# The first three steps of a decoder layer's pipeline written out in an order of their own on every engine

### What does this kernel compute?

```python
# three blocks, each x + f(layernorm(x))
def attn(x):                         # 32 heads, query latent 12, key/value latent 4
    C_q, C_kv = x @ Wq_d + bq_d, x @ Wkv_d + bkv_d
    q = (C_q @ W_qk + b_qk).reshape(b, s, 32, 4)
    scores = einsum('bqhd,bkd->bhqk', q, C_kv) / sqrt(4)
    V = (C_kv @ Wv_u + bv_u).reshape(b, s, 32, 16)
    return einsum('bhqk,bkhd->bqhd', softmax(scores), V).reshape(b, s, 512) @ Wo + bo
def xattn(up, down):                 # C = 64 channels, 512 columns against 128
    q, k, v = Wq @ up, Wk @ down, Wv @ down
    return Wskip @ up + v @ softmax(q.T @ k / sqrt(64)).T
def ffn(x):                          # 8 LoRA branches of rank 16
    h = einsum('bsd,nrd->nbsr', x, lora_A)
    return x @ W.T + bias + einsum('nbsr,nor->bso', h, lora_B * (2 * lora_weights)[:, None, None])
```

### What does the change do?

Steps 0 to 2 are no longer run by the loop: each engine has a function `early()` that lists their work, with the preparation of the weights between it. The loads of the cross-attention weights go from SyncE to ScalarE's queue (4 instead of 7), `lora_B` comes in one load instead of four and is put in order by a GpSimd copy, and the load of the FFN weight is issued behind that of pair 2's rows. The residual adds `cvec` to rows of `x` that are loaded a second time, in phase 2 instead of phase 1, so the load of a pair's rows waits no longer for it. The rows of `lora_A` and of the FFN weight are centred before they are summed (statistics on VectorE, minus the mean on GpSimd, the addition on ScalarE); `ffn_mean` and `ffn_center` are gone. The bias product takes four 32-row parts and one folding product. The phases' functions are otherwise moved unchanged.

```diff
 # SyncE
-            (bo; seven loads of xwq, xwk, xwv, xws; lw; four of lb; la; fw; fbias, in this order)
+            sp.dma_start(lw[:], ...).then_inc(s["ld_lora"], 16)
+            sp.dma_start(lb[:].rearrange("p n c r -> p n (c r)"),
+                         io["L0_ffn_lora_B"].rearrange("n (p c) r -> p n (c r)", c=DC)).then_inc(s["ld_lora"], 16)
+            sp.dma_start(la[:], io["L0_ffn_lora_A"].rearrange("n r d -> (n r) d")).then_inc(s["ld_lora"], 16)
             def p0_load(n, u):
                 sp.wait_ge(s["xn"], done(n, u, 2))
-                sp.wait_ge(s["x0b"], done(n, u, 2))
+            def p2_load(n, u):                    # in a step: behind p0_load, ahead of p1_out
+                if has(n, u, 2):
+                    sp.wait_ge(s["x1"], done(n, u, 2))
+                sp.dma_start(x0b[u][:], x_d[bass.ds((n * 2 + u) * P, P), :]).then_inc(ld_r[u], 16)
+            def early():
+                p0_load(1, 0)
+                sp.dma_start(fw[:], io["L0_ffn_W"].rearrange("(c p) n -> p c n", p=P)).then_inc(s["ld_fw"], 16)
+                p1_out(0, 0); p1_in(0, 0)
+                sp.dma_start(bo[:], ...); p2_load(0, 0); sp.dma_start(fbias[:], ...)
+                p1_out(0, 1); p2_out(0, 0); p1_in(0, 1); p2_in(0, 0)
 # GpSimd
+            def lora_rows():
+                pool.wait_ge(s["ld_lora"], 16 * 3)
+                nc.gpsimd.tensor_copy(lbc[:], lb[:].rearrange("p n c r -> p c n r")).then_inc(s["lbc"], 1)
+            def row_mean(j):
+                pool.wait_ge(s["wmv"], 1 + j)
+                nc.gpsimd.tensor_tensor(wneg[:, j:j + 1], wmv[:, j, 0:1], minus1[:], ALU.mult).then_inc(s["wneg"], 1)
-                    nc.gpsimd.tensor_tensor(x0b[u][:], xin[u][:], cvec[:], ALU.add)     # p1_residual
+                nc.gpsimd.tensor_tensor(x0b[u][:], x0b[u][:], cvec[:], ALU.add)         # p2_residual
+            def early():
+                p0_rstd(0, 0); up_weights(); masks(); p0_rstd(0, 1); p1_q(0, 0); p1_values(0, 0)
+                p0_rstd(1, 0); lora_rows()
+                for j in range(1 + DC):
+                    row_mean(j)
+                p1_q(0, 1); p1_values(0, 1); p2_split(0, 0); p2_residual(0, 0)
 # ScalarE
+            for tile, name in ((xwk, "Wk"), (xwv, "Wv"), (xws, "Wskip")):
+                act.dma_start(tile[:], io[f"L0_xattn_{name}"].rearrange("a (k b) -> a k b", k=1).broadcast_to([CD, 2, CD]))
+            def center(j):
+                rows = la if j == 0 else fw[:, j - 1]
+                act.wait_ge(s["wneg"], 1 + j)
+                nc.scalar.activation(rows[:], rows[:], ACT.Identity, bias=wneg[:, j:j + 1]).then_inc(s["wc"], 1)
+            def early():
+                p0_xT(0, 0); value_weights(); p1_lat(0, 0); cross_weights(); p1_qT(0, 0); p1_c(0, 0)
+                p0_xT(0, 1); out_weights(); p1_lat(0, 1)
+                for j in range(3):
+                    center(j)
+                out_bias(); p1_qT(0, 1); p1_c(0, 1); lora_coef()
+                for j in range(3, 1 + DC):
+                    center(j)
+                p0_xT(1, 0); p2_max(0, 0)
+                for k in range(3):
+                    ffn_weights(k)
 # VectorE
-                    nc.vector.tensor_tensor(weff[:, k], weff[:, k], M[3][:], ALU.subtract)   # ffn_center
+            def row_stats(j):
+                (waits for ld_lora at j = 0, for ld_fw at j = 1)
+                rows = la if j == 0 else fw[:, j - 1]
+                nc.vector.bn_stats(wst[:, j], rows[:]).then_inc(s["wst"], 1)
+                dve.wait_ge(s["wst"], 1 + j)
+                nc.vector.bn_aggr(wmv[:, j], wst[:, j]).then_inc(s["wmv"], 1)
+            def early():
+                p0_norm(0, 0); halves(); p0_xn(0, 0); p0_norm(0, 1); value_weights(); p0_xn(0, 1)
+                p1_qc(0, 0); p0_norm(1, 0); row_stats(0); p0_xn(1, 0)
+                for j in range(1, 1 + DC):
+                    row_stats(j)
+                p1_qc(0, 1); p2_max(0, 0, 1); p2_max(0, 0, 0); lora_b(); out_bias(); p2_max(0, 1, 1)
 # TensorE
-                    ins = mm(M[2][:], bvT[:, c:c + 1].broadcast_to([P, P]), wo[:, c], start=(c == 0), stop=(c == DC - 1))
+                    ins = mm(M[2][32 * c:32 * c + 32, :], bvT[:, c:c + 1].broadcast_to([P, 32]), wo[:, c], start=True, stop=True)
+                mm(M[1][:], fold[:], cvec4[:], start=True, stop=True).then_inc(s["cvec_ps"], 1)   # out_bias
-                    ins = mm(M[3][:], meanw[:], weff[:, k], start=(k == 0), stop=(k == DC - 1))      # ffn_mean
             def ffn_weights(k):
-                pe.wait_ge(s["lbT"], 1)
+                if k == 0:
+                    pe.wait_ge(s["lbT"], 1)
+                    pe.wait_ge(s["wc"], 1 + DC)
+                elif k == 1:
+                    pe.wait_ge(s["cvec"], 1)
+            def early():
+                p0_xT(0, 0); value_weights(); p1_lat(0, 0); p1_qc(0, 0); cross_weights()
+                out_weights(0); p1_cT(0, 0); out_weights(1); out_weights(2); p0_xT(0, 1); out_weights(3)
+                p1_lat(0, 1); out_bias_parts(); p1_qc(0, 1); p2_scores(0, 0, 1); p2_scores(0, 0, 0)
+                p1_cT(0, 1); lora_b(); out_bias(); p0_xT(1, 0); p2_maxT(0, 0)
+                for k in range(3):
+                    ffn_weights(k)
+                p2_scores(0, 1, 1)      # the ordinary steps begin at step 3; ffn_weights(3) is in its p2_maxT
```

More of the change, by code:

```diff
@@ L178, in decoder @@
         ld_x = [sem(f"s_xin{u}") for u in range(2)]
+        ld_r = [sem(f"s_xres{u}") for u in range(2)]
         ld_c = [sem(f"s_cin{u}") for u in range(2)]
@@ L188, in decoder, with run @@
         FIRST = PHASES + 2
-        def run(eng, step, prepare):
+        EARLY = 3
+        def run(eng, step):
             def pairs(i):
                 return [(i - k) // 2 if 0 <= i - k < PAIRS else None for k in range(PHASES)]
-            for i in range(FIRST):
-                if i in prepare:
-                    prepare[i]()
+            for i in range(EARLY, FIRST):
                 step(i % 2, pairs(i))
@@ L244, in _ @@
[L244 to L248, removed]
@@ new lines, in p2_out, with p2_in @@
+            def p2_out(n, u):
+                sp.wait_ge(s["mx0T"], done(n, u))
+                sp.nop(nofuse=True)
+                sp.dma_start(m_scr[u], mx0T[u][:]).then_inc(m_out[u], 16)
+            def p2_in(n, u):
+                sp.wait_ge(m_out[u], nth(n, 1))
+                sp.nop(nofuse=True)
+                for b in range(2):
+                    sp.dma_start(qst[u][64 * b + KROWS:64 * b + KALL, :],
+                                 m_scr[u].rearrange("(b a h) q -> b a (h q)", b=2, a=NPART)[b]).then_inc(m_in[u], 16)
@@ new lines, in p1_out, with p1_in @@
+            def p1_out(n, u):
+                if has(n, u, 2):
+                    sp.wait_ge(q_in[u], nth(n - 1, 6))
+                    sp.nop(nofuse=True)
+                sp.wait_ge(s["qpart"], done(n, u))
+                sp.nop(nofuse=True)
+                sp.dma_start(q_scr[u].rearrange("k p q -> p k q"),
+                             qpart[u][:].rearrange("p b a q -> p (b a) q")).then_inc(q_out[u], 16)
+            def p1_in(n, u):
+                sp.wait_ge(q_out[u], nth(n, 1))
+                sp.nop(nofuse=True)
+                if has(n, u, 2):
+                    sp.wait_ge(s["b0_0"], done(n, u, 2))
+                    sp.nop(nofuse=True)
+                for b in range(2):
+                    rows = q_scr[u][NPART * b:NPART * (b + 1)].rearrange("a (j h) q -> (a j) (h q)", j=LAT)
+                    for part in range(NPART):
+                        r0 = 64 * b + part * NPART * LAT
+                        sp.dma_start(qst[u][r0:r0 + NPART * LAT, :], rows).then_inc(q_in[u], 16)
@@ new lines, in p5_rstd, with p5_bias @@
+            def p5_rstd(n, u):
+                if has(n, u, 1):
+                    pool.wait_ge(s["y"], done(n, u, 1))
+                rstd(ve3[:], mv3[:, 1:2], rs3[:], "mv3", "ve3", "rs3", n, u)
+            def p5_bias(n, u):
+                if not has(n, u, 1):
+                    pool.wait_ge(s["ld_fb"], 16)
+                pool.wait_ge(s["x2s"], done(n, u))
+                if has(n, u, 1):
+                    pool.wait_ge(s["y"], done(n, u, 1))
+                nc.gpsimd.tensor_tensor(x2b[:], x2s[:], fbias[:], ALU.add).then_inc(s["x2b"], 1)
@@ new lines, in p5_y_halves @@
+            def p5_y_halves(n, u):
+                dve.wait_ge(s["rs3"], done(n, u))
+                dve.wait_ge(s["x2b"], done(n, u))
+                dve.wait_ge(y_out[u], nth(n - 1, 1))
+                for k in range(2):
+                    cols, at = half_of(k)
+                    dve.wait_ge(s["ffn_half"], k + 1)
+                    dve.nop(nofuse=True)
+                    nc.vector.scalar_tensor_tensor(y[u][:, cols], W[1][:, at], rs3[:], x2b[:, cols],
+                                                   ALU.mult, ALU.add).then_inc(s["y_half"], 1)
@@ new lines, in p0_xT, with p1_lat @@
+            def p0_xT(n, u):
+                pe.wait_ge(s["xn"], done(n, u))
```

(173 more changed lines are left out.)

973 lines of the change are left out of this document (408 added, 565 removed).

### Where does the old version spend its time?

The page is one execution under the profiler, slowest core; times in us unless marked ns, Lnnn a source line. Parts: engine busy times, 40 slices in busy tenths (PEclk is TensorE's granted clock), DMA queues, the critical chain, the costliest instruction groups (busy, mean ns, idle before and its releaser), DMA issues.

```text
span 316.4 us, 7895 instructions
## 1 busy us (share of the span) xinstructions
PE 278.9 (88%) x2599; PEld 171.4 (54%) x2599; DVE 195.7 (62%) x420; ACT 152.8 (48%) x366; POOL 123.1 (39%) x334
## 2 busy tenths in 40 slices
PE   0497486797989999999999999999999998989775
PEld 0253364354747475656566565756565656454554
DVE  4405343435868586868686868677777767555532
ACT  1220134442565656556565747474746555554410
POOL 5303312330535353636263727363626252312302
PEclk9999589767999999999999999999999999999998
DMA  4861402021131313131313122222223211000000
GB/s 125 187 200 39 106 6 62 16 56 32 44 91 44 90 44 90 45 91 44 91 46 85 53 77 57 74 57 74 63 67 76 65 42 59 16 33 35 0 33 34
DMA packets 31338, 20.16 MB, mean 64 GB/s; under 512 B 22329, under 2 KB 24686, under 8 KB 31314
## 3 DMA queue, kind: packets, MB, share of 16 engines
q1 hardware_dynamic: 28706, 18.27, 21.2%
q10 hardware_dynamic: 2608, 1.58, 1.7%
HBM read 13.68 MB, written 6.16 MB: 63 GB/s over the span
## 4 chain that ended last, share of the span: by engine, by line
PE 72%; issue 9%; DVE 8%; POOL 4%; ACT 3%; DMA 2%; SPq 1%; ACTq 0%; POOLq 0%; DVEq 0%
PE bank L1184 17%; PE wide L1132 6%; PE bank L1111 5%; PE bank L1080 5%; PE bank L1155 4%; PE wide L1167 4%; PE wide L1143 4%; PE wide L1062 4%; PE bank L985 3%; PE bank L1087 2%; PE wide L1033 2%; PE bank L1177 2%; PE bank L1101 2%; DMA xin<-in_x 2%; ACT p L596 2%
## 5 line engine op out<-in xcount | busy, mean ns | idle before, releaser
L1184 PE MATMUL bank<-weff,x2T 128*128 128x512 f32 x120 | 60.9, 612 | 0.8 <-ACT x2s L649 0.8
L769 DVE TENSOR_REDUCE mx<-wide 128x16 f32<-128x1024 f32 x32 | 39.0, 1220 | 18.2 <-PE wide L1033 18.2
L596 ACT ACTIVATE p<-wide,zero 128x1024 f32<-128x1024 f32 x32 | 35.9, 1121 | 17.1 <-PE wide L1062 17.1
L383 POOL TENSOR_TENSOR ve<-mv,epsc 128x1 f32<-128x1 f32 x32 | 6.1, 190 | 95.8 <-DVE mv L812 95.8
L624 ACT ACTIVATE ex<-wide,nmx 128x128 f32<-128x128 f32 x128 | 34.6, 380 | 3.0 <-POOL nmx L458 2.7
L634 ACT ACTIVATE x1c<-x,nmean 128x512 f32<-128x512 f32 x16 | 11.6, 723 | 41.2 <-POOL nmean L451 41.2
L1184 PEld LDWEIGHTS bank<-weff,x2T 128*128 128x128 f32 x120 | 19.4, 190 | 21.2 <-issue 19.9
L805 DVE TENSOR_TENSOR x<-bank,x0b 128x512 f32<-128x512 f32 x16 | 11.1, 692 | 26.0 <-PE bank L1111 26.0
L399 POOL TENSOR_TENSOR x0b<-xin,cvec 128x512 f32<-128x512 f32 x16 | 20.3, 1269 | 13.4 <-DVE cvec L718 13.4
L471 POOL TENSOR_TENSOR x2b<-x2s,fbias 128x512 f32<-128x512 f32 x16 | 20.4, 1272 | 8.4 <-ACT x2s L649 8.4
L985 PE MATMUL bank<-identf,xn 128*128 128x128 f32 x64 | 12.5, 327 | 12.6 <-DVE xn L746 12.6
(11 more groups left out here) (147 smaller groups left out, 556.7 us busy)
## 6 DMA issues: line engine op xcount, KB each, us to landing
qst<-q_scr SPq DMA_DIRECT2D x96, 48.0 KB
out_y<-y SPq DMA_DIRECT2D x15, 256.0 KB, 2.0
xin<-in_x SPq DMA_DIRECT2D x14, 256.0 KB, 2.7
q_scr<-qpart SPq DMA_DIRECT2D x16, 96.0 KB, 2.0
wo<-in_L_attn_Wo SPq DMA_DIRECT2D x1, 1024.0 KB, 5.1
fw<-in_L_ffn_W SPq DMA_DIRECT2D x1, 1024.0 KB
cin<-in_ctx ACTq DMA_DIRECT2D x16, 64.0 KB, 2.0
xin<-in_x ACTq DMA_DIRECT2D x2, 256.0 KB, 2.9
```

Of the source, the lines that this page charges most:

```text
L596: nc.scalar.activation(p0[:, cols], W[k][:], ACT.Exp, bias=zero[:], scale=float(LAT) ** -0.5).then_inc(s[f"e0_{k}"], 1)
L769: nc.vector.tensor_reduce(mx0[u][:, :, half], W[k][:].rearrange("p (b h c) -> p b h c", b=2, c=S), AX_X, ALU.max)\
L1184: ins = mm(M[3][:, 0:D], x2T[u][:, c, :], weff[:, c], start=(c == 0), stop=(c == DC - 1))
```

### How fast was the old version?

| | |
|---|---|
| median of 3 runs | 315.72 us (315.41 to 316.52) |
| the profiled execution's own time | 318.25 us |
| its span | 316.4 us |
| busy share PE, DVE, ACT, POOL | 88%, 62%, 48%, 39% |
| mean granted TensorE clock | 0.957 of full speed |
| chain that ended last | PE 72%, issue 9%, DVE 8%, POOL 4% |
| queries' store to DRAM, median to landing | 2.0 us |
| load of a pair's rows, median to landing | 2.7 us |

### What did the forecast say?

The prediction saw the gain in the fill, where TensorE waits, and in the second step behind; from about 85 us TensorE rarely rests. 315.7 - 11 - 4.5 = 300 us, plus 1 us for new waits: 301 us, range 295 to 309.

### What happened to the run time?

The edit saved 4.8% of the run time.

The kernel after takes 301.27 us (median of 4 runs, 299.24 to 301.45), beside 316.12 us for the kernel before (315.41 to 317.92): a ratio of 0.952, 95% interval 0.947 to 0.956, faster. The profiled execution has a span of 299.6 us.

What follows compares the result with a forecast made beforehand.

Steps and rivals of the forecast that it cites:

- 11 us up to pair 0's first exact scores: In the fill: first exact scores at about 33.5 us, 11 us earlier than 44.59; TensorE's own work keeps it from more.
- 4.5 us for the mean product: Second step behind the fill: mean product of 4.62 us and subtraction of 0.78 us leave the chain, 4.5 us counted.
- 1 us for new waits: Between the interleaved orders: 1 us added to the forecast time for new waits.
- The path that was forecast for the fill: Queries' store out at about 14 us, reload landing near 20, first exact scores at about 33.5 us.
- the smaller bulk queue ahead of the reload: In the fill: with less bulk loading ahead of it, the queries' reload should land near 20 us.
- What held pair 1 back: Pair 1's queries behind five row statistics and three centrings that wait for the FFN weight; its reload at about 30 us.
- The queries' reload behind the bulk loads: In the fill before: queries sent at 15.35 us, reload issued only at 22.13 behind bulk loads, while TensorE waits.
- expected no change of the clock there: Stretch around the mean product and subtraction: granted clock of 0.66 before, expected to stay unchanged.
- it still has to wait for the exponentials: Second step: exponentials, needed by the next product, end a little after the mean product's start, so 4.5 of 5.4 us count.
- The forecast for the steady part: From about 85 us on TensorE never rests for long; the extra 256 KB load per pair and later residual should not show.

### Why was the prediction right, and where a term of it was not?

The forecast was a sum: 315.7 us, less 11 us up to pair 0's first exact scores (the products that go into the exponentials), less 4.5 us for the mean product (`ffn_mean`), in the second step behind, plus 1 us for new waits, 301 us. Measured were 301.27 us. Two marks of the traces serve below: the start of these first exact scores, and the start of pair 0's skip product (the cross attention's product with `Wskip`), in the second step behind them.

The main cause: TensorE is done sooner with the preparation of the weights while the pipeline fills. The first exact scores start at 33.86 us instead of 44.59, 10.73 of the 13.92 us that are won by pair 0's skip product. Three parts of the change were undone together, with all loads and the early centring kept: the out-projection again in one block, the bias product again in whole rows of 128, and GpSimd again waiting for a weight ahead of the first normalization. That put the first exact scores back to 42.80 us and the time from 301.27 to 307.66 us: 6.4 of the 14.85 us belong to these three parts. With the block alone undone the first exact scores came at 36.46 us and the time was 302.67 us, so the interleaving is the smaller share. The larger one is the earlier start and the shorter bias product. Between the kernel before and the one with the block alone, TensorE's first product moves from 8.30 to 6.59 us, 1.71 us, since GpSimd no longer waits for a weight ahead of the first normalization, and the bias product takes 1.00 us instead of 3.52 from its start to that of the first rough scores (the coarse products for the maxima), 2.52 us; together that is 4.23 of the 4.54 us by which these rough scores come earlier (26.36 to 21.82). With the three parts undone the awaited weight landed 1.19 us later than in the kernel before, so the 6.4 us are somewhat too large as a price of these parts.

The path that was forecast for the fill. The first exact scores were put at 33.5 us and came at 33.86, the queries' store at about 14 us and came at 14.40, and the reload was to land near 20: TensorE's rough scores, released by it, start at 21.06. That step held in its times. Its reason, the smaller bulk queue ahead of the reload, is not shown as the cause of the gain: no kernel had the new order on TensorE with the old loads.

What held pair 1 back. The forecast had its queries stand behind five row statistics and three centrings that wait for the FFN weight. The chain that ended last in the kernel after does pass through that load (8.03 us) and the statistics. But with the early centring taken out, the first exact scores came only 0.63 us earlier, little more than the 0.39 us by which this mark differed between two kernels that are the same up to it. From 22.73 to 32.56 us the chain is TensorE's own work without a pause, LoRA, bias and three FFN products. The reason was wrong in size, the moment right.

The loads. The residual's own load, alone in the kernel before, brought 313.97 us, 2.1 us less than the 316.06 us measured beside it, and the first exact scores 2.90 us earlier. Issuing the FFN's loads late on top of it brought 313.91 us, no gain: the queries' reload was issued at 17.33 us instead of 21.65, but the first rough scores started at 26.01 instead of 26.10. The queries' reload behind the bulk loads, with which the prediction opened, was thus a visible delay that did not hold up these scores in the kernel before: TensorE was busy with its block of out-projection and bias products until 26.4 us. With the FFN's loads late, LoRA's weights came late too and TensorE waited 2.88 us for them, so that time is no clean price of the loads.

The mean product, the term that was mis-sized. The forecast counted 4.5 us for taking 4.62 us of products and 0.78 us of subtractions out of the second step behind the first exact scores, and expected no change of the clock there. Put back into the kernel after, they cost 0.7 us (301.98 against 301.27, intervals overlapping), and the step from pair 1's exact scores to pair 0's skip product took 16.63 us with them and 15.79 without: 0.84 us. The step that failed is the clock, which was held to stay as it was. With the mean product TensorE worked from 51.17 us on without a pause and was granted full speed by 58 us; without it there is a pause of 0.76 us ahead of the value product, and TensorE stayed at 0.50 until 64 us. Seven groups of matmuls behind it, from the value product to the output product, took 8.64 us instead of 5.06 (the sum of 1.93, 1.12, 1.06, 0.70, 1.11, 1.06 and 1.66, against 1.07, 0.66, 0.60, 0.45, 0.66, 0.60 and 1.02): 3.6 us more for the same work, where 4.55 us were removed. In the time of the step this reads so: the value product starts 3.51 us sooner after pair 1's exact scores (6.69 us instead of 10.20 behind them), since it still has to wait for the exponentials, as the forecast had allowed; but from there to the skip product it takes 9.10 us instead of 6.43, and 2.67 us are lost again. A dead product of 1.59 us put into the pause brought the clock back by 58 us, and the skip product came 2.01 us earlier, 1.60 of them behind pair 1's exact scores, which shows the clock as cause and not as a companion. In time that kernel measured 300.23 us, which the intervals do not tell from 301.27.

Of this clock the Trainium skill says, in "TensorE: Matmul & The Clock Gate", Part 1, that "the default state is throttled, and activity releases the throttle". The traces here agree: the granted clock rose between 56 and 58 us, behind unbroken work, in the two kernels with a product in that place, and between 64 and 66 us in the one without.

Why the sum came out right all the same. Up to the skip product it is 10.73 us to the first exact scores, 0.44 us in the first step behind (16.08 against 15.64) and 2.75 us in the second (18.54 against 15.79). Of these 2.75 the mean product is 0.84; the other 1.91 is the difference between the kernel before (18.54) and the kernel after with the mean product (16.63). The product takes 4.83 us in the one and 4.55 in the other, but in the kernel before TensorE fell to 0.50 once more behind it, from 76 us on, and the output product took 1.92 us against 1.02:

```profile
76.96 1.92 PE L1111 MATMUL bank<-mout,ctxT 128*128 128x512 f32 x2
```

So the forecast gave 4.5 us where 2.75 came, and the microsecond added for new waits was not needed. Another 0.79 us came between the first and the last skip product. That the sum met the measured time within 0.3 us is luck as far as the second term goes: 0.84 us of it came for the reason given, and the rest from where the half-speed stretches happened to lie and from terms that the forecast did not have.

The forecast for the steady part held: from the ninth pair on, the distance between skip products is 15.1 to 15.2 us in both kernels, until the pipeline drains; the second load of the rows does not show. The profiled spans differ by 16.8 us, 2 us more than the medians. The last FFN product of that one trace before ran partly at half speed (granted clock 0.61 from 308 to 312 us), which was not so in the trace after.

What stays open: how the rest of the gain, 8.5 us between the kernel with the three parts undone (307.66) and the kernel before (316.12), divides. The own load alone is 2.1 of it; the parts do not add up, since undoing one moves the stretches in which TensorE runs at half speed. Neither the kernel after with the old loads nor the kernel before with the early centring alone was run. In the kernel after the queries' reload does release the first rough scores, so there the lighter queue may well be needed.

### What carries over to other kernels?

In the fill of a pipeline, look at what TensorE, in its fixed order, does while the first data are under way: weight preparation in a block that begins late and ends late sets the start of everything behind it, and a load that arrives earlier does not move what stands behind that block as long as the block ends later. Here an earlier start and a shorter product in it were worth more than the interleaving. Before pricing work that leaves a stretch with pauses, read the granted clock of the stretch with it: work between two pauses may be what brings the full clock back, and then its removal is worth far less than its duration. Undo parts together as well as alone, and compare by a mark in the trace, as the time of the whole varied by more than 1 us from run to run; but know the mark's own spread too, 0.4 us here.

### What did the runs show of the hardware?

The bias product as four products onto 32 rows each took 1.04 us for 8 passes, where 8 passes onto 128 rows had taken 3.60 us in the kernel before: that fits four products running at the same time. The Trainium skill says so in "TensorEngine Tiling (Array Packing)", Key Properties: different tiles can run matmuls in parallel; this trace agrees. The four parts have to be summed, and the folding product that does it took 1.92 us more, at a granted clock of 0.50 and behind the first rough scores.

The column of the granted clock is not to be taken for the pace of TensorE ahead of its first fall. It shows 1.00 for the first 20 us in both kernels, but the first two passes of the out-projection in the kernel after took 2.05 us and the last two, at 17.43 us, 1.02.
